# Attention scores in 64x64 tiles of TensorE, four padded head blocks instead of eight, one exponential per 128 tokens

## The chip, the cores and the metric

One Trainium2 chip, one of its NeuronCores. The metric is the device time of one launch in microseconds (us). The kernel before takes 384.48 us, the median of three runs between 384.38 and 385.88.

## The reference

4096 tokens (64 sequences of 64) with 256 features pass through two blocks. First cross-attention: layer norm of x, then q from x, k and v from a context of 64 tokens per sequence, 16 heads of 16 features, scores clipped and masked, softmax, output projection, a scaled and normed residual. Then a feed-forward block with 8-bit activations and ternary weights (256 to 2 x 1024, silu gate, 1024 to 256).

```python
q = proj(hs, Wq, bq, S); k = proj(at, Wk, bk, T); v = proj(at, Wv, bv, T)
scores = jnp.einsum('bhsd,bhtd->bhst', q, k) / scale          # scale = 4
scores = jnp.where(attend, jnp.clip(scores, -50.0, 50.0), -10000.0)
probs = jax.nn.softmax(jnp.clip(scores, -50.0, 50.0), axis=-1)
ctx = jnp.einsum('bhst,bhtd->bhsd', probs, v)
```

## The kernel before

The tokens are worked in 8 groups of 512 (8 sequences), a group in 4 tiles of 128 tokens (two sequences, called e = 0 and 1). Features lie on partitions in KC = 2 chunks c of 128, which is 8 heads each. Step k of the main loop does the attention of group k ("attend"), the feed-forward part of group k - 1 ("feed"), and the first projections of group k + 1 ("ahead"). Step 0 (first_step) has no feed part, steps 1 to 5 are a hardware loop, steps 6, 7 and 8 are written out; step 8 has only the feed part.

Each engine has its own instruction queue, worked strictly in the order of the program, and all orders are written by hand; engines meet at counting semaphores only. TensorE's order in a step is: scores, z_turn (transposes of the quantized feed-forward input z8), x_turn of the next group, gate_value of tile 0, weigh (probabilities times v) of tiles 0 to 2, and so on, down to k_project and v_project of the next group. ScalarE starts a step with the exponentials (exps), then z_evac (it copies the transposed z8 out of PSUM, L812), loads the silu table (L742), and goes on with silu. VectorE starts with feed_quant (zd, zt L1074, z8 L1077), and only then clips the exponentials (clip, L1004). GpSimd starts with the mask bounds and feed_norm (powers, L408), then feed_scales, then clips the last tile (clip_last, L370).

The scores of one tile and one chunk are one unit u = 2t + c: for each of the two sequences one fp32 matmul with kT (128 rows, 64 columns) as the stationary and q_bd as the moving operand (L556). q_bd holds q block-diagonally: for each of the 8 heads of a chunk a copy of 512 tokens in which only the 16 rows of that head are not zero. GpSimd zeroes it once at the start (L420), and the SP queue fills it with 16 DMAs per group (spread_q, L281). A unit fills one of three PSUM banks (bank0 to bank2), which projections and other stages use too, and one exponential of 512 columns (L805) empties it. The same three banks' guards stand in x_turn and weigh. The profile counts two matmul instructions for each fp32 matmul of the program.

In first_step TensorE runs scores unit 0, then x_turn(1), weight_sums (L484) and output_bias (L476), then units 1 to 7 with the q projections of group 1 between. VectorE waits for output_bias (L1196) and then scales and rounds the feed-forward weights (L994, L995), with the clips of group 0 between. Before the loop, VectorE casts and splits w_q, w_k and w_v (L1164, L235), for which q_project(0) waits.

Of the kernel before, what the change touches and what calls it, by code (L numbers as in the profile page):

```python
# [27 lines left out]
P = 128  # L28
# [9 lines left out]
HPC = HEADS // KC  # L38
VS = HD + 1
# [13 lines left out]
SCORE_BANK = (0, 1, 2)  # L53
# [9 lines left out]
def build_program(nc, x, ctxT, maskT, wqT, wkT, wvT, woT, bqc, bkc, bvc, bo, gamma, beta, rscale,  # L63
                  norm_w, wgvT, woutT, ident, out):
    stack = ExitStack()
    with stack:
# [104 lines left out]
        x_early = [[gv_ps[:, i, c, :] for c in range(KC)] for i in (0, 1)]  # L171
# [36 lines left out]
        stood_dve, stood_pool = sem("stood_dve"), sem("stood_pool")  # L208
# [30 lines left out]
        def _(sp):  # L239
# [33 lines left out]
            def spread_q(k, c):  # L273

                sp.wait_ge(q_copied, nth(k, KC, c))
                if c == 0 and starts(k):
                    sp.wait_ge(qbd_zeroed, 1)
                elif c == 0:
                    sp.wait_ge(scores_ready, nth(k - 1, 8, 7))
# [31 lines left out]
        def _(pool):  # L311
# [51 lines left out]
            def clip_last(k):  # L363

                pool.wait_ge(top_ready, nth(k, 1, 0))
                for c in range(KC):
                    pool.wait_ge(exp_done, nth(k, 8, 6 + c))
                    stand()
                    p = probs[:, c * HPC:(c + 1) * HPC, TILES - 1, :]
# [98 lines left out]
        def _(pe):  # L468
# [74 lines left out]
            def scores(k, u):  # L543

                t, c = divmod(u, KC)
                if u == 0:
                    pe.wait_ge(k_copied, nth(k, KC, 1))
                if u < KC:
                    pe.wait_ge(q_spread[c], 16 * HPC * (k + 1))
                if u in (1, 2):  # L550
                    pe.wait_ge(v_copied, nth(k, 2, u - 1))
                if u >= 3:
                    pe.wait_ge(exp_done, nth(k, 8, u - 3))
                for e in range(2):
                    s = 2 * t + e
                    mm = nc.tensor.matmul(bank[SCORE_BANK[u % 3]][e * SEQ:(e + 1) * SEQ, :], kT[:, c, s * SEQ:(s + 1) * SEQ],  # L556
                                          q_bd[:, c, :, s * SEQ:(s + 1) * SEQ], start=True, stop=True)
                mm.then_inc(scores_ready, 1)

            def weigh(k, t, ahead):  # L560
# [6 lines left out]
                if t == 0:  # L567
                    pe.wait_ge(exp_done, nth(k, 8, 7))
                elif t < 3 and ahead:
# [6 lines left out]
                for h in range(HPC):  # L576
                    for c in range(KC):
                        for half in range(2):
                            row = c * SEQ + half * 32
                            mm = nc.tensor.matmul(where[row:row + 32, :, h, :],  # L580
                                                  probs[:, c * HPC + h, t, half * 32:half * 32 + 32],
# [34 lines left out]
            def gate_value(k, t):  # L616
                for half in range(2):
                    if t == 0 and half == 0:
                        pe.wait_ge(z8T_copied, nth(k, 1, 0))

# [23 lines left out]
            def step(k, attend, feed, ahead, far):  # L644
                if attend:
                    for u in range(8):
                        scores(k, u)
# [5 lines left out]
                if feed:  # L653
                    gate_value(k, 0)
# [4 lines left out]
                if feed:  # L659
                    gate_value(k, 1)  # L660
# [3 lines left out]
                if feed:  # L664
                    h_turn(k, 0)
                    gate_value(k, 2)
# [5 lines left out]
                if feed:  # L672
                    h_turn(k, 1)
                    gate_value(k, 3)
# [24 lines left out]
            for c in range(KC):  # L699
                x_turn(0, c, x_early[0][c])  # L700
# [8 lines left out]
            def first_step():  # L709
                for u in range(8):  # L710
# [22 lines left out]
        def _(act):  # L733
# [48 lines left out]
            def k_evac(k, c):  # L782
                act.wait_ge(k_ready, nth(k, KC, c))
                if c == 0 and not starts(k):
                    act.wait_ge(scores_ready, nth(k - 1, 8, 7))
# [14 lines left out]
            def exps(k, u):  # L800
                t, c = divmod(u, KC)
                act.wait_ge(scores_ready, nth(k, 8, u))
                if c == 0 and not starts(k):
# [444 lines left out]
```

## Time and profile before

| what | value |
|---|---|
| median of three runs | 384.48 us (384.38 to 385.88) |
| span of the profiled execution | 383.6 us, which is its own time; 0.9 us less than the median |
| TensorE matmul busy | 312.0 us (81%) |
| VectorE busy | 314.9 us (82%) |
| ScalarE busy | 279.0 us (73%) |
| GpSimd busy | 175.1 us (46%) |
| L556, matmuls of the scores | 57.4 us busy, 256 instructions |
| L805, exponentials | 38.2 us busy, 64 instructions of 597 ns |

How to read it: busy time is an average over a step whose parts have different limits, so an engine at 82% need not be the bound anywhere in particular, and taking work from it need not shorten the step. What counts is the chain of waits, which follows the work that ended last backwards, and the timeline of each engine around the changed instructions. PE is TensorE, DVE VectorE, ACT ScalarE, POOL GpSimd, SP the queue that issues the DMAs.

### The profile page before, as it was taken

Reading aid. Unit: us, or ns where it says so; the run is one execution under the profiler, and the core shown is the slowest. Engines: PE = TensorE matmul, PEld = TensorE weight load, DVE = VectorE, ACT = ScalarE, POOL = GpSimd, SP = SyncE. Lnnn points to the kernel's source line nnn. Section 1 sums busy time; section 2 is a strip of 40 time slices with the busy share of each in tenths; the row PEclk is TensorE's granted clock in tenths of the full one; section 3 lists DMA queues with packets and bytes.
Section 4 is the critical chain, followed back from the end, with each engine's and each line's share of the span. In section 5 each row is a group of like instructions: output and inputs, shape, how many; then the busy total and the mean of one; then the engine's idle time right before and its main releaser. Section 6 shows DMA issues by size and latency. Waiting matters only on the chain.

```text
span 383.6 us, 10474 instructions
## 1 busy us (share of the span) xinstructions
PE 312.0 (81%) x3761; PEld 206.1 (54%) x3784; DVE 314.9 (82%) x736; ACT 279.0 (73%) x423; POOL 175.1 (46%) x281
## 2 busy tenths in 40 slices
PE   0288779799988999899989998999899977823664
PEld 0165366467835684568455855586467634611232
DVE  1997979788988898989898889989698968994672
ACT  2428567689879897979797988888899666711563
POOL 3812615864186517661568056904690372134000
PEclk9999999899999999999999999999999999965975
DMA  7864025000231022302140215011301120000000
GB/s 240 259 238 124 26 48 175 3 4 19 79 114 64 14 82 71 107 6 62 50 155 0 60 49 165 0 51 44 126 3 49 50 68 3 29 15 14 1 29 27
DMA packets 23337, 26.12 MB, mean 68 GB/s; under 512 B 3984, under 2 KB 18960, under 8 KB 23056
## 3 DMA queue, kind: packets, MB, share of 16 engines
q1 hardware_dynamic: 23312, 25.79, 22.0%
q8 instruction: 15, 0.25, 0.3%
q14 instruction: 10, 0.08, 0.1%
HBM read 17.39 MB, written 4.19 MB: 56 GB/s over the span
## 4 chain that ended last, share of the span: by engine, by line
DVE 31%; PE 25%; issue 14%; POOL 14%; ACT 9%; SPq 3%; DMA 2%; ACTq 0%; POOLq 0%; DVEq 0%
PE gv_ps L626 7%; PE bank L600 6%; POOL root L408 5%; DVE x L1046 3%; DVE hmax L1091 3%; PE bank L504 3%; DVE stat L1050 3%; DVE wraw L1089 3%; ACT sg L835 3%; DVE stat L1030 2%; PE ffn_ps L641 2%; SPq L281 2%; POOL rstd L396 2%; PE ffn_ps L635 2%; DVE wraw L1074 2%
## 5 line engine op out<-in xcount | busy, mean ns | idle before, releaser
L626 PE MATMUL gv_ps<-w_gv,z8T 128*128 128x512 bf16 x233 | 59.0, 396 | 8.3 <-ACT z8T L812 5.8
L556 PE MATMUL bank<-q_bd,kT 128*64 128x512 f32 x256 | 57.4, 596 | 1.3 <-DMA q_bd<-qT 1.3
L1089 DVE TENSOR_TENSOR wraw<-gv_ps,sg 128x512 f32<-128x512 f32 x64 | 41.3, 682 | 12.1 <-PE gv_ps L626 6.2
L840 ACT ACTIVATE wraw<-wraw,hq 128x1024 f32<-128x1024 f32 x32 | 36.8, 1149 | 19.6 <-DVE hq L1098 19.6
L805 ACT ACTIVATE probs<-bank 128x512 f32<-128x512 f32 x64 | 38.2, 597 | 14.7 <-PE bank L556 14.4
L835 ACT ACTIVATE sg<-gv_ps,cg 128x512 f32<-128x512 f32 x64 | 40.4, 679 | 3.3 <-PE gv_ps L626 3.2
L353 POOL TENSOR_TENSOR hd<-hm,cgo 128x1 f32<-128x1 f32 x32 | 7.0, 218 | 75.3 <-DVE hm L1096 75.3
L626 PEld LDWEIGHTS gv_ps<-w_gv,z8T 128*128 128x128 bf16 x256 | 23.6, 101 | 32.9 <-issue 7.0
L1091 DVE TENSOR_REDUCE hmax<-wraw 128x1 f32<-128x1024 f32 x32 | 39.0, 1220 | 1.1
L641 PE MATMUL ffn_ps<-w_out,h8T 128*128 128x256 bf16 x256 | 35.9, 287 | 3.3 <-ACT h8T L845 3.3
L845 ACT ACTIVATE h8T<-ffn_ps 128x1024 bf16<-128x1024 bf16 x32 | 32.7, 1021 | 7.7 <-PE ffn_ps L635 7.7
L556 PEld LDWEIGHTS bank<-q_bd,kT 128*64 128x64 f32 x256 | 17.4, 136 | 33.8 <-issue 26.7
L641 PEld LDWEIGHTS ffn_ps<-w_out,h8T 128*128 128x128 bf16 x256 | 25.4, 102 | 12.8 <-ACT h8T L845 4.0
L1103 DVE TENSOR_SCALAR h<-wraw 128x1024 bf16<-128x1024 f32 x32 | 24.9, 778 | 8.8 <-ACT wraw L840 8.8
L580 PE MATMUL bank<-v_bd,probs 128*32 128x34 f32 x2048 | 24.5, 198 | 8.6 <-issue 4.2
L600 PE MATMUL bank<-w_o,avT 128*128 128x256 f32 x128 | 30.5, 382 | 0.0
L635 PE MATMUL ffn_ps<-eye,h 128*128 128x128 bf16 x256 | 20.1, 222 | 12.8 <-DVE h L1103 7.9
L580 PEld LDWEIGHTS bank<-v_bd,probs 128*32 128x32 f32 x2048 | 21.3, 109 | 16.9 <-issue 9.2
L235 POOL TENSOR_TENSOR ctx_low<-ctx_t,ctx_high 128x512 fp32r<-128x512 f32 x14 | 19.0, 1377 | 23.8 <-ACT ctx_high L774 23.8
L635 PEld LDWEIGHTS ffn_ps<-eye,h 128*128 128x128 bf16 x256 | 15.6, 99 | 20.6 <-DVE h L1103 17.3
L600 PEld LDWEIGHTS bank<-w_o,avT 128*128 128x128 f32 x128 | 23.6, 190 | 3.1
L387 POOL TENSOR_TENSOR xb<-xb,beta_b 128x256 f32<-128x256 f32 x32 | 25.1, 815 | 0.0
(130 smaller groups left out, 720.4 us busy)
## 6 DMA issues: line engine op xcount, KB each, us to landing
x_t<-x SPq DMA_DIRECT2D x8, 512.0 KB, 3.7
ctx_t<-ctxT SPq DMA_DIRECT2D x16, 256.0 KB, 3.9
xb<-x SPq DMA_DIRECT2D x8, 512.0 KB, 4.9
q_bd<-qT SPq DMA_DIRECT2D x128, 32.0 KB, 1.9
y_out<-wraw SPq DMA_DIRECT2D x32, 128.0 KB, 1.7
wraw<-wgvT SPq DMA_DIRECT2D x2, 1024.0 KB, 9.3
wraw<-woutT SPq DMA_DIRECT2D x1, 1024.0 KB, 13.2
w_q<-wqT SPq DMA_DIRECT2D x1, 256.0 KB, 3.4
```

The source lines that it names most:

```text
L556: mm = nc.tensor.matmul(bank[SCORE_BANK[u % 3]][e * SEQ:(e + 1) * SEQ, :], kT[:, c, s * SEQ:(s + 1) * SEQ], q_bd[:, c, :, s * SEQ:(s + 1) ...
L580: mm = nc.tensor.matmul(where[row:row + 32, :, h, :], probs[:, c * HPC + h, t, half * 32:half * 32 + 32], v_bd[:, t, c * HPC + h, :], star ...
L600: mm = nc.tensor.matmul(bank[O_BANK[half]][:, j * D:(j + 1) * D], avT[:, t, c, :], w_o[:, c, :], start=c == 0, stop=c == KC - 1)
L626: mm = nc.tensor.matmul(gv_ps[:, half, part, :], z8T[:, i, t * P:(t + 1) * P], w_gv8[:, i, at:at + GROUP], start=i == 0, stop=i == KC - 1)
L635: mm = nc.tensor.transpose(ffn16[:, i * P:(i + 1) * P], h8[:, t % 2, i * P:(i + 1) * P], eye16[:, :])
L641: mm = nc.tensor.matmul(ffn_ps[:, 0:D], h8T[:, i, :], w_out8[:, i, :], start=i == 0, stop=i == HC - 1)
L805: nc.scalar.activation(probs[:, c * HPC:(c + 1) * HPC, t, :], bank[SCORE_BANK[u % 3]][:, :].rearrange("p (h s) -> p h s", s=SEQ), ACT.Exp, ...
L835: nc.scalar.activation(sg[:, half, :], gv_ps[:, half, 1, :], ACT.Silu, scale=cg[:, t:t + 1]).then_inc(silu_ready, 1)
L840: nc.scalar.activation(ht[:, t % 2, :], h_t[:, t % 2, :, :].rearrange("p a b -> p (a b)"), ACT.Copy, bias=ROUND, scale=hq[:, t % 2:t % 2 + ...
L845: nc.scalar.activation(h8T[:, :, :].rearrange("p c n -> p (c n)"), ffn16, ACT.Copy).then_inc(h8T_copied, 1)
L1089: nc.vector.tensor_tensor(h_t[:, b, half, :], gv_ps[:, half, 0, :], sg[:, half, :], ALU.mult).then_inc(h_ready, 1)
L1091: nc.vector.tensor_reduce(hmax[:, b:b + 1], h_t[:, b, :, :], AX.XY, ALU.max, apply_absolute_value=True).then_inc(hmax_ready, 1)
```

## The change

The scores of a 128-token tile become one unit. TensorE is addressed in 64-row by 64-column tiles: rows 0 to 63 and 64 to 127 (four heads each, index r) are separate matmuls, so that the zero padding needs only four blocks (HPR) instead of eight. A tile has 8 matmuls (2 chunks, 2 sequences, 2 row halves) of 64 rows, 64 columns and 256 moving columns, where it had 4 of 128 rows, 64 columns and 512 moving columns. They go to gv_ps, the four PSUM banks of the feed-forward gate: tile t uses the pair gv_ps[:, t % 2], and row half r its own bank. One exponential of 1024 columns empties a pair. probs is laid out by tile, so that it is contiguous. q_bd, and with it the memset at the start, is half as large; the DMAs that fill it are the same in number and size. Scores now wait for both chunks of q_bd at once; their other waits follow the new banks, gate_value waits for the exponentials of tiles 2 and 3, and x_turn and weigh lose waits for exponentials. In first_step, x_turn(1), weight_sums and output_bias move from behind the first of eight units to behind the second of four tiles, and the q projections of group 1 behind all of them; on ScalarE the copies of x_turn(1) move to behind the second exponential, followed directly by ctx_highs(1), and q_evac(1) behind all exponentials.

```diff
+ROWS = 2
+HPR = HPC // ROWS
+HALF = P // ROWS
-        q_bd = sb("q_bd", [P, KC, HPC, GROUP])
+        q_bd = sb("q_bd", [P, KC, HPR, GROUP])
-        probs = sb("probs", [P, HEADS, TILES, SEQ])
+        probs = sb("probs", [P, TILES, ROWS, KC * HPR * SEQ])
...
                 for h in range(HPC):
-                    sp.dma_start(q_bd[HD * h:HD * h + HD, c, h, :],
+                    sp.dma_start(q_bd[HD * h:HD * h + HD, c, h % HPR, :],
...
             def x_turn(k, c, where=None):
-                    pe.wait_ge(exp_done, nth(k - 1, 8, 5 + c))
+                    if c == 0:
+                        pe.wait_ge(v_copied, nth(k - 1, 2, 1))
+                    else:
+                        pe.wait_ge(k_copied, nth(k - 1, KC, 1))
...
-            def scores(k, u):
-
-                t, c = divmod(u, KC)
-                if u == 0:
+            def scores(k, t):
+
+                if t == 0:
                     pe.wait_ge(k_copied, nth(k, KC, 1))
-                if u < KC:
-                    pe.wait_ge(q_spread[c], 16 * HPC * (k + 1))
-                if u in (1, 2):
-                    pe.wait_ge(v_copied, nth(k, 2, u - 1))
-                if u >= 3:
-                    pe.wait_ge(exp_done, nth(k, 8, u - 3))
-                for e in range(2):
-                    s = 2 * t + e
-                    mm = nc.tensor.matmul(bank[SCORE_BANK[u % 3]][e * SEQ:(e + 1) * SEQ, :], kT[:, c, s * SEQ:(s + 1) * SEQ],
-                                          q_bd[:, c, :, s * SEQ:(s + 1) * SEQ], start=True, stop=True)
+                    for c in range(KC):
+                        pe.wait_ge(q_spread[c], 16 * HPC * (k + 1))
+                if t >= 2:
+                    pe.wait_ge(exp_done, nth(k, TILES, t - 2))
+                elif not starts(k):
+                    pe.wait_ge(h_ready, nth(k - 1, 8, 6 + t))
+                pe.sem_inc(stood_pe, 1)
+                for c in range(KC):
+                    for e in range(2):
+                        s = 2 * t + e
+                        for r in range(ROWS):
+                            mm = nc.tensor.matmul(gv_ps[e * SEQ:(e + 1) * SEQ, t % 2, r, c * HPR * SEQ:(c + 1) * HPR * SEQ],
+                                                  kT[r * HALF:(r + 1) * HALF, c, s * SEQ:(s + 1) * SEQ],
+                                                  q_bd[r * HALF:(r + 1) * HALF, c, :, s * SEQ:(s + 1) * SEQ],
+                                                  start=True, stop=True, tile_position=(r * HALF, e * SEQ))
                 mm.then_inc(scores_ready, 1)
...
             def first_step():
-                for u in range(8):
-                    scores(0, u)
-                    if u == 0:
+                for t in range(TILES):
+                    scores(0, t)
+                    if t == 1:
                         for c in range(KC):
-                            x_turn(1, c, x_early[1][c])
+                            x_turn(1, c)
                         weight_sums()
                         output_bias()
-                    if u in (4, 5):
-                        q_project(1, u - 4, q_early[1][u - 4])
+                pe.wait_ge(exp_done, TILES - 1)
+                for c in range(KC):
+                    q_project(1, c, q_early[1][c])
...
-                nc.scalar.activation(probs[:, c * HPC:(c + 1) * HPC, t, :],
-                                     bank[SCORE_BANK[u % 3]][:, :].rearrange("p (h s) -> p h s", s=SEQ),
+                nc.scalar.activation(probs[:, t, :, :].rearrange("p r n -> p (r n)"),
+                                     gv_ps[:, t % 2, :, :].rearrange("p r n -> p (r n)"),
                                      ACT.Exp, scale=HD ** -0.5).then_inc(exp_done, 1)
```

## Rows read from the trace of the kernel before

**Rows 1.** First line of the page.
```profile
span 383.6 us, 10474 instructions
```
**Rows 2.** Chain of waits, 187 to 192 us (start us, us, what).
```profile
187.07 2.39 POOL root L408
...
191.51 0.70 DVE z L1077
```
**Rows 3.** Timeline of TensorE, 172 to 196 us, step 4.
```profile
172.77 1.89 PE L600 MATMUL bank<-w_o,avT 128*128 128x256 f32 x8
...
184.81 7.09 PE L556 MATMUL bank<-q_bd,kT 128*64 128x512 f32 x32
192.35 0.61 PE L612 MATMUL ffn_ps<-eye,z 128*128 128x128 bf16 x8 [0.46 <-DVE z L1077]
...
194.46 1.67 PE L626 MATMUL gv_ps<-w_gv,z8T 128*128 128x512 bf16 x7 [0.62 <-ACT z8T L812]
```
**Rows 4.** Timeline of ScalarE, 184 to 194 us.
```profile
184.92 1.23 ACT L795 ACTIVATE v_bd<-bank 64x512 f32<-64x512 f32 x2 [0.47 <-PE bank L504]
...
191.95 0.60 ACT L805 ACTIVATE probs<-bank 128x512 f32<-128x512 f32 x1 [0.18 <-PE bank L556]
193.08 1.02 ACT L812 ACTIVATE z8T<-ffn_ps 128x1024 bf16<-128x1024 bf16 x1 [0.54 <-PE ffn_ps L612]
```
**Rows 5.** Timeline of GpSimd at the start, 8 to 41 us.
```profile
8.37 6.92 POOL L420 MEMSET q_bd<- 128x8192 f32 x1
15.23 1.91 POOL L421 MEMSET v_bd<- 128x2176 f32 x1
...
36.17 4.38 POOL L235 TENSOR_TENSOR xhT_low<-xhT,xhT_high 128x512 fp32r<-128x512 f32 x2 [9.10 <-ACT xhT_high L766]
```
**Rows 6.** Timeline of VectorE at the start, 10 to 50 us.
```profile
10.43 7.16 DVE L1164 CAST w_q_high<-w_q 128x256 fp32r<-128x256 f32 x2 [4.00 <-DMA w_v<-wvT]
...
34.62 0.42 DVE L1196 TENSOR_TENSOR bo_b<-ffn_ps,bo_b 128x256 f32<-128x256 f32 x1 [1.78 <-PE ffn_ps L476]
...
37.24 2.18 DVE L995 TENSOR_SCALAR wraw<-wraw 128x2048 f32<-128x2048 f32 x1
...
48.09 1.23 DVE L995 TENSOR_SCALAR wraw<-wraw 128x2048 f32<-128x2048 f32 x1
49.24 0.75 DVE L1004 TENSOR_SCALAR probs<-probs,top 128x1024 f32<-128x1024 f32 x1
```
**Rows 7.** Chain of waits, last of the q_bd transfers of step 0.
```profile
33.90 1.94 DMA q_bd<-qT
```
**Rows 8.** Timeline of TensorE, 31 to 40 us, step 0.
```profile
31.16 1.08 PE L556 MATMUL bank<-q_bd,kT 128*64 128x512 f32 x4
32.17 1.09 PE L494 MATMUL gv_ps<-eye,xh 128*128 128x128 f32 x8
33.10 0.51 PE L484 MATMUL ffn_ps<-wsum,ones 128*128 128x2 f32 x4
33.47 1.11 PE L476 MATMUL ffn_ps<-w_o,bv_rep 128*128 128x256 f32 x4
35.89 3.65 PE L556 MATMUL bank<-q_bd,kT 128*64 128x512 f32 x16 [1.31 <-DMA q_bd<-qT]
```
**Rows 9.** Timeline of TensorE, 72 to 73 us, step 1.
```profile
72.47 0.97 PE L612 MATMUL ffn_ps<-eye,z 128*128 128x128 bf16 x8 [2.06 <-DVE z L1077]
```
**Rows 10.** Windows: length, busy us of PE, PEld, DVE, ACT, POOL, PEclk, DMA, GB/s.
```profile
72.50:76.00 3.50, 3.28 (x18) 2.84 (x20) 3.34 (x10) 2.41 (x3) 2.85 (x3) 0.51 0.02 5
```
**Rows 11.** Timeline of VectorE, step 1: the quantized input.
```profile
71.63 0.69 DVE L1077 TENSOR_SCALAR z<-wraw 128x1024 bf16<-128x1024 f32 x1
```
**Rows 12.** Chain of waits, the same instruction in steps 2 and 3, and step 8's gate.
```profile
111.94 0.71 DVE z L1077
...
151.72 0.70 DVE z L1077
...
352.53 3.21 PE gv_ps L626 x7
```

More of the change, by code:

```diff
@@ L169, in build_program @@
         ffn_ps = stack.enter_context(nc.psum_tensor("ffn_ps", [P, GROUP], F32))
-        x_early = [[gv_ps[:, i, c, :] for c in range(KC)] for i in (0, 1)]
+        x_early = [gv_ps[:, 0, c, :] for c in range(KC)]
         q_early = [[gv_ps[:, i, c, :] for c in range(KC)] for i in (1, 0)]
@@ L566, in weigh @@
                     pe.wait_ge(last_probs_ready, nth(k, 2, 1))
-                if t == 0:
-                    pe.wait_ge(exp_done, nth(k, 8, 7))
-                elif t < 3 and ahead:
+                if 0 < t < 3 and ahead:
                     pe.wait_ge(xT_copied, nth(k + 1, KC, t - 1))
@@ L614, in z_turn, with gate_value @@
                 mm.then_inc(z8T_ready, 1)
-            def gate_value(k, t):
+            def gate_value(k, t, attend):
                 for half in range(2):
@@ L619, in gate_value @@
                         pe.wait_ge(z8T_copied, nth(k, 1, 0))
+                    if t == 0 and attend:
+                        pe.wait_ge(exp_done, nth(k, TILES, 2 + half))
                     n = 2 * t + half - 2
@@ L653, in step @@
                 if feed:
-                    gate_value(k, 0)
+                    gate_value(k, 0, attend)
                 if attend:
@@ L659, in step @@
                 if feed:
-                    gate_value(k, 1)
+                    gate_value(k, 1, attend)
                 if attend:
@@ L665, in step @@
                     h_turn(k, 0)
-                    gate_value(k, 2)
+                    gate_value(k, 2, attend)
                     down(k, 0)
@@ L673, in step @@
                     h_turn(k, 1)
-                    gate_value(k, 3)
+                    gate_value(k, 3, attend)
                     down(k, 1)
@@ L699, in _ @@
             for c in range(KC):
-                x_turn(0, c, x_early[0][c])
+                x_turn(0, c, x_early[c])
             pe.wait_ge(w_split, 3 * KC)
@@ L798, in v_evac, with exps @@
                 ins.then_inc(v_copied, 1)
[L800 to L803, printed above, removed]
+            def exps(k, t):
+                act.wait_ge(scores_ready, nth(k, TILES, t))
+                if not starts(k):
                     act.wait_ge(weighed, nth(k - 1, TILES, t))
-                nc.scalar.activation(probs[:, c * HPC:(c + 1) * HPC, t, :],
-                                     bank[SCORE_BANK[u % 3]][:, :].rearrange("p (h s) -> p h s", s=SEQ),
+                nc.scalar.activation(probs[:, t, :, :].rearrange("p r n -> p (r n)"),
+                                     gv_ps[:, t % 2, :, :].rearrange("p r n -> p (r n)"),
                                      ACT.Exp, scale=HD ** -0.5).then_inc(exp_done, 1)
@@ L855, in step @@
                 if attend:
-                    for u in range(8):
-                        exps(k, u)
+                    for t in range(TILES):
+                        exps(k, t)
                 if feed:
@@ L912, in _ @@
             for c in range(KC):
-                x_evac(0, c, x_early[0][c])
+                x_evac(0, c, x_early[c])
             x_highs(0)
@@ L925, in first_step @@
             def first_step():
-                for u in range(8):
-                    exps(0, u)
-                    if u == 0:
+                for t in range(TILES):
+                    exps(0, t)
+                    if t == 1:
                         for c in range(KC):
-                            x_evac(1, c, x_early[1][c])
+                            x_evac(1, c)
                         x_highs(1)
-                    if u == 3:
                         ctx_highs(1)
-                    if u in (5, 6):
-                        q_evac(1, u - 5, q_early[1][u - 5])
+                for c in range(KC):
+                    q_evac(1, c, q_early[1][c])
                 for part in range(KC + 1):
```

22 lines of the change are left out of this document (11 added, 11 removed).

## The prediction

> **What bounds the kernel now.** I read the page's first line for the span [rows 1], then the chain of waits, then each engine's timeline around the changed instructions. The chain in the middle of a step does not run through the scores. It runs through GpSimd's powers and VectorE's quantization, which end with z8 at 191.51 + 0.70 = 192.21 [rows 2]. TensorE has by then finished the step's scores and stood 0.46 us waiting for z8 before z_turn starts at 192.35 [rows 3]. ScalarE's last exponential ends at 191.95 + 0.60 = 192.55, and z_evac, the next in its queue, starts at 193.08, released by z_turn and not by the exponentials [rows 4]. So in a loop step the scores and their exponentials, though they are the second largest item of TensorE, fill time that a different chain sets, with 0.46 us to spare on TensorE and 0.54 on ScalarE. VectorE and GpSimd clip only after feed_quant and feed_scales, so earlier exponentials don't move the clips either.
>
> The start differs. VectorE's first weight cast is issued at 10.43, and the two casts of w_q take 7.16 us together: they end at 17.59, just after GpSimd's memsets of q_bd (8.37 to 15.29) and of v_bd (to 17.14) are over [rows 5, 6]. q_project, its copy, and 16 DMAs of q_bd follow one another, and the last lands at 33.90 + 1.94 = 35.84 [rows 7]. From 34.62, when output_bias is there, until the last clip ends at 49.99, VectorE works almost without a pause [rows 6], and what follows in step 0 hangs on it.
>
> **The change part by part.**
>
> *Scores.* In step 0, 16 recorded matmuls of 512 columns take 3.65 us, 0.22 each [rows 8], as long as one of 256 columns in the output projection (8 in 1.89, about 0.22 with its tail taken off) [rows 3]. At the same time per column one of 512 columns would need 0.43: two ran at once, one per sequence, in the two column halves. A tile (8 recorded) costs about 1.72 us. The new tile has 16 recorded matmuls of 256 columns, 0.215 each. With four at once it costs 0.86 us, with two at once (the row halves one after the other) 1.72. No row shows row halves; column tiles overlap in the nearest rows, so I take 0.86 and keep 1.72 as the end. The Trainium skill, "TensorE: Matmul & The Clock Gate", Part 3, "Measured speedup vs the span model", says that row and column tiles compose and that a pack takes about one matmul's time plus a few ns per tile; by it the tile costs 0.86, while carrying the row of two at once over unchanged gives 1.72, and only the start's sum would change, by 1.7 us. No run here shows row halves yet.
>
> *Exponentials.* One of 1024 columns from PSUM takes 1.02 (z_evac has that shape) against 2 x 0.60 [rows 4]. Four follow v_evac's end (184.92 + 1.23 = 186.15): they end near 190.2 instead of 192.55. TensorE runs tiles 0 and 1 from 184.8 to 186.5, tile 2 after the first exponential (187.2), tile 3 after the second, and is done near 189.0. Both gains end at z_turn, which still waits for z8 until 192.35: worth nothing in steps 1 to 7. Below nothing: TensorE's pause before z_turn grows from 0.46 to about 3.3 us.
>
> *What the pause costs.* Step 1 shows it. There TensorE stood still for 2.06 us before z_turn [rows 9], and the granted clock was 0.51 from 72.5 to 76.0 [rows 10], the 1.2 GHz level. z_turn took 0.97 instead of 0.61. From z8 to z8, step 1 took 111.94 - 71.63 = 40.31 us and step 2 151.72 - 111.94 = 39.78 [rows 11, 12]: a price of 0.53 us. With a pause of 3.3 us I expect the lower level in most of steps 2 to 7, somewhere between the end of the scores and gate_value. If it falls on gate_value (1.67 at full rate, 3.21 for the same seven recorded instructions in step 8 at the lower one [rows 3, 12]) silu and the hidden product come up to 1.2 us late. Ends per step 0 and 1.2; I take 0.55, the row's, so 6 x 0.55 = 3.3 us. Step 1 pays its price already. The skill's rule in the same page, "Why this matters for your kernels", is that idle gaps between bursts put the engine back to half rate; it speaks against this change, and the trace agrees, at 2.06 us.
>
> *Memset.* q_bd halves: 6.92 becomes 3.46. The cast waits for both memsets, so casts, q_project and the DMAs come 3.46 us earlier: the last transfer lands at 32.38.
>
> *Order in step 0.* Scores of tile 0 now need both chunks, so TensorE, done with v_project at 31.16 - 3.46 = 27.70 [rows 8], stands until 32.4. Then two tiles (1.72), x_turn (0.93), weight_sums (0.37) and output_bias (1.11) [rows 8] must run before VectorE can start: 32.4 + 4.13 = 36.5, against 34.58 now. That is +1.9 us, with the memset's gain already inside: before, x_turn and the sums ran while the second chunk was under way, and now they are queued behind it. The 4.7 us standstill before it should also bring the lower clock; if it lasts as long as the 3.5 us of rows 10, half of them is lost, +1.7. Sum +3.6. Ends: +1.9 (full clock, four at once) and +6.5 (two at once at the lower clock). The memset's gain alone would be -3.46, which is no end, because output_bias cannot come earlier than the transfers allow.
>
> *At nothing:* the clips (same 1024 elements, now contiguous, behind feed_quant; if they grew, silu's idle VectorE time after them would hide it); clip_last, whose first half now waits for the last exponential (190.2, GpSimd is busy with powers and scales until about 193); ctx_highs and q_evac in step 0, ahead of need because VectorE holds the end; gate_value's new waits, met before z_evac; h_ready, met in the step before; SP's queue, unchanged in order and length.
>
> *Sum.* Span 383.6 + 3.6 + 3.3 = 390.5. The span is 0.9 below the median of 384.48, so 391.4 us, 1.8% slower.
>
> **The rivals.**
>
> *The clock price is hidden in the loop.* Step 1's excess could have another cause, since it is the loop's first pass. Then only the start counts, +1.9 to +3.6: 386.4 to 388.1, about 387.3. Against it: z_turn, which is on the chain, took 0.97 there [rows 9] against 0.61 [rows 3].
>
> *Row halves run one after the other.* Then tiles keep 1.72 us, no pause grows in the loop, and the start pays 1.72 more than its +1.9 to +3.6: about 389. For it: nothing in this trace overlaps in rows.
>
> *Faster, through VectorE and GpSimd.* In step 0 a rounding pass of VectorE takes 2.18 us beside GpSimd's splits (4.38 for two) and 1.23 alone [rows 5, 6]. Two such passes and two stretched clips cost about 4.0 us. If the new order puts the splits beside waits instead, VectorE's stretch shrinks by that. With the start's least loss, 384.5 + 1.9 - 4.0 = 382.4. It decides from the point where the splits start after the second rounding pass, or end before the first; I expect them about 1 us after output_bias, as now (36.17 against 34.62).
>
> **How the numbers follow.** Forecast 0.56, hidden clock price 0.20, row halves in turn 0.14, faster 0.10. 0.5% is 1.9 us, about what a measurement here tells from no change. Faster: 0.08, from the last. Within 0.5% (382.6 to 386.4): 0.08 of the second case, 0.02 each of forecast and last, 0.12. Slower: 0.80. The range reaches from the second case's low end, 386.2, to 396.5: the start at +5 with 1.2 in each of six steps.
>
> **What would show it.** Right: a cast of w_q that ends near 14; output_bias near 38; one exponential of 1.02; a granted clock of 0.5 around z_turn in most steps; z8 to z8 near 40.3. Wrong: z8 to z8 below 39.78, VectorE's weight chain starting before 34.62, or a clock of 1.00 across z_turn.

## The result, and the profile after

The changed kernel takes 394.28 us, the median of four runs between 394.02 and 394.70; the kernel before took 384.47 beside it (384.38 to 385.88). The ratio is 1.0246, with a 95% interval of 1.0223 to 1.0269: 2.5% slower. The forecast was 391.4, with a range to 396.5. The profiled execution took 394.70; the first line of its page gives a span 9.3 us longer than that of [rows 1]:

```profile
span 392.9 us, 10990 instructions
```

I compared the two kernels by one mark, the end of VectorE's z8 in each step (L1077 before, L1086 after), which the chain of waits runs through [rows 2, 11, 12]. A period is the time from this mark to the next one, and the tail is what follows the last mark. The shift is the time after minus the time before at the mark itself.

| us | step 1 | 2 | 3 | 4 | 5 | 6 | 7 | 8 (tail) |
|---|---|---|---|---|---|---|---|---|
| z8 ends, before | 72.33 | 112.63 | 152.42 | 192.21 | 232.00 | 271.88 | 310.98 | 349.85 |
| z8 ends, after | 77.06 | 118.13 | 158.40 | 198.75 | 239.34 | 279.19 | 319.77 | 360.31 |
| shift | +4.74 | +5.50 | +5.99 | +6.55 | +7.33 | +7.31 | +8.79 | +10.46 |
| period, before | 40.30 | 39.79 | 39.79 | 39.80 | 39.88 | 39.10 | 38.87 | 33.75 |
| period, after | 41.07 | 40.27 | 40.35 | 40.59 | 39.85 | 40.58 | 40.54 | 32.59 |

Of the 9.3 us, 4.74 are there before the loop's first mark, 5.72 come in the seven periods, and the tail gives 1.16 back.

TensorE's timeline in step 0, step 1 (beside [rows 9]), step 4 (beside [rows 3]) and step 5. Columns: start us, us, engine, line, operation, out<-in, tile, shape, count, and in brackets the idle time before it and what ended it:

```profile
32.47 3.27 PE L563 MATMUL gv_ps<-q_bd,kT 64*64 64x256 f32 x32 [4.11 <-DMA q_bd<-qT]
35.66 1.42 PE L499 MATMUL bank<-eye,xh 128*128 128x128 f32 x8
...
37.28 1.11 PE L478 MATMUL ffn_ps<-w_o,bv_rep 128*128 128x256 f32 x4
38.32 1.96 PE L563 MATMUL gv_ps<-q_bd,kT 64*64 64x256 f32 x32
...
77.21 0.94 PE L620 MATMUL ffn_ps<-eye,z 128*128 128x128 bf16 x8 [4.59 <-DVE z L1086]
...
191.36 1.96 PE L563 MATMUL gv_ps<-q_bd,kT 64*64 64x256 f32 x32
193.90 2.01 PE L563 MATMUL gv_ps<-q_bd,kT 64*64 64x256 f32 x32 [0.58 <-ACT probs L815]
198.90 0.61 PE L620 MATMUL ffn_ps<-eye,z 128*128 128x128 bf16 x8 [2.99 <-DVE z L1086]
...
200.88 3.22 PE L636 MATMUL gv_ps<-w_gv,z8T 128*128 128x512 bf16 x8 [0.46 <-ACT z8T L822]
...
239.48 0.61 PE L620 MATMUL ffn_ps<-eye,z 128*128 128x128 bf16 x8 [3.01 <-DVE z L1086]
...
241.47 1.89 PE L636 MATMUL gv_ps<-w_gv,z8T 128*128 128x512 bf16 x8 [0.50 <-ACT z8T L822]
```

Two tiles of scores in a row take 1.96 us at the full clock: the work is done in half the time, as planned. TensorE then stands 2.99 us until z8, where it stood 0.46 before. In step 1, where it had stood 2.06 before, it now stands 4.59. In step 4 the gate's first eight matmuls take 3.22 us; in step 5, after a pause just as long, they take 1.89. ScalarE's timeline in step 4 (beside [rows 4]):

```profile
192.73 1.94 ACT L815 ACTIVATE probs<-gv_ps 128x1024 f32<-128x1024 f32 x2
195.12 1.94 ACT L815 ACTIVATE probs<-gv_ps 128x1024 f32<-128x1024 f32 x2 [0.46 <-PE gv_ps L563]
199.62 1.02 ACT L822 ACTIVATE z8T<-ffn_ps 128x1024 bf16<-128x1024 bf16 x1 [2.56 <-PE ffn_ps L620]
```

The exponentials end at 197.06 and ScalarE, too, waits for z_turn. The windows view shows the clock. Columns: window, length, then busy us (with counts) of PE, PEld, DVE, ACT and POOL, the granted clock PEclk as a share of 2.4 GHz, DMA share, GB/s. The first two stretches are in step 0, then one each in steps 1 to 6:

```profile
32.96:36.37 3.41, 3.41 (x32) 2.21 (x25) 0.00 (x0) 1.62 (x2) 0.00 (x0) 0.50 0.74 251
46.61:60.26 13.65, 9.16 (x271) 7.90 (x272) 10.96 (x23) 6.39 (x6) 1.74 (x5) 0.50 0.14 34
77.33:80.74 3.41, 3.41 (x19) 2.68 (x18) 3.25 (x10) 2.45 (x3) 2.76 (x3) 0.50 0.00 0
118.29:121.70 3.41, 3.41 (x19) 2.75 (x20) 3.25 (x9) 2.27 (x2) 2.87 (x3) 0.50 0.93 308
159.25:162.66 3.41, 3.41 (x14) 1.78 (x13) 2.87 (x11) 3.08 (x4) 2.28 (x2) 0.50 0.92 313
200.21:203.62 3.41, 2.95 (x9) 1.02 (x8) 2.86 (x10) 2.50 (x4) 1.67 (x2) 0.50 0.83 234
239.34:243.40 4.06, 3.42 (x36) 2.10 (x40) 3.68 (x11) 3.16 (x5) 2.94 (x5) 1.00 0.97 316
278.72:282.13 3.41, 2.79 (x17) 2.63 (x18) 2.46 (x4) 1.73 (x2) 3.23 (x5) 0.50 0.76 249
```

0.50 is the 1.2 GHz level. It is granted near the end of the pause, between 0.62 us before z_turn starts (step 6) and 1.31 us after (step 4), in every one of these steps but step 5, whose stretch stays at 1.00 and whose period, 39.85, is the only one that equals the one before (39.88).

The start, first on VectorE (beside [rows 6]):

```profile
9.58 4.40 DVE L1173 CAST w_q_high<-w_q 128x256 fp32r<-128x256 f32 x2 [3.35 <-DMA w_v<-wvT]
...
38.43 0.42 DVE L1205 TENSOR_TENSOR bo_b<-ffn_ps,bo_b 128x256 f32<-128x256 f32 x1 [9.21 <-PE ffn_ps L478]
...
41.33 2.39 DVE L1003 TENSOR_SCALAR wraw<-wraw,winv 128x2048 f32<-128x2048 f32 x1
43.75 2.19 DVE L1004 TENSOR_SCALAR wraw<-wraw 128x2048 f32<-128x2048 f32 x1
...
53.41 0.25 DVE L1020 RECIPROCAL zr<-bank 128x16 f32<-128x16 f32 x1
...
60.80 0.76 DVE L1033 TENSOR_TENSOR d_t<-bank,bo_b 128x256 f32<-128x256 f32 x2 [2.59 <-PE bank L608]
```

Then GpSimd's timeline (beside [rows 5]):

```profile
8.17 3.51 POOL L422 MEMSET q_bd<- 128x4096 f32 x1
...
38.89 2.49 POOL L237 TENSOR_TENSOR xhT_low<-xhT,xhT_high 128x512 fp32r<-128x512 f32 x2 [15.44 <-ACT xhT_high L777]
```

And the chain of waits, with the last transfer of q_bd (beside [rows 7]):

```profile
30.28 1.94 DMA q_bd<-qT
```

The casts end 3.6 us earlier (13.98 against 17.59) and q_bd is there at 32.22 instead of 35.84. But output_bias comes 3.81 us later (38.43 against 34.62), because it is now queued behind two tiles that wait for q_bd. VectorE stands 9.21 us before it. Further on, the two instructions on VectorE that correspond to 53.41 and 60.80, in the kernel before:

```profile
49.90 0.25 DVE L1011 RECIPROCAL zr<-bank 128x16 f32<-128x16 f32 x1
...
56.05 0.76 DVE L1024 TENSOR_TENSOR d_t<-bank,bo_b 128x256 f32<-128x256 f32 x2 [0.69 <-PE bank L600]
```

The first comes 3.51 us later in the changed kernel and the second 4.75: VectorE waits 2.59 us for TensorE's output projection, which runs in the second stretch at 0.50, where it waited 0.69.

### The profile page after: what moved, and what is told of

Read it like the earlier page. It is cut to its first block, busy times and chain, and to the rows that moved or that the text cites. A ratio compares the mean times of both kernels' runs of the same rounds, so it can differ in the third digit from the quotient of the medians.

```text
span 392.9 us, 10990 instructions
## 1 busy us (share of the span) xinstructions
PE 303.2 (77%) x4040; PEld 216.6 (55%) x4040; DVE 310.6 (79%) x736; ACT 274.5 (70%) x391; POOL 169.6 (43%) x281
## 3 DMA queue, kind: packets, MB, share of 16 engines
HBM read 17.39 MB, written 4.19 MB: 55 GB/s over the span
## 4 chain that ended last, share of the span: by engine, by line
PE 31%; DVE 25%; POOL 19%; issue 13%; ACT 5%; SPq 3%; DMA 2%; POOLq 0%; DVEq 0%; ACTq 0%
PE gv_ps L636 8%; PE bank L608 7%; POOL root L410 5%; PE bank L509 4%; DVE x L1055 3%; DVE stat L1059 3%; PE ffn_ps L651 2%; DVE stat L1039 2%; PE bank L588 2%; SPq L283 2%; POOL rstd L398 2%; PE ffn_ps L645 2%; DVE hmax L1100 2%; POOL probs L372 2%; POOL xhT_low L237 2%
## 5 line engine op out<-in xcount | busy, mean ns | idle before, releaser
L636 PE MATMUL gv_ps<-w_gv,z8T 128*128 128x512 bf16 x256 | 69.6, 421 | 3.2 <-ACT z8T L822 3.2
L636 PEld LDWEIGHTS gv_ps<-w_gv,z8T 128*128 128x128 bf16 x256 | 25.3, 106 | 35.0 <-issue 12.2
L563 PE MATMUL gv_ps<-q_bd,kT 64*64 64x256 f32 x512 | 33.0, 396 | 8.1 <-DMA q_bd<-qT 4.1
L855 ACT ACTIVATE h8T<-ffn_ps 128x1024 bf16<-128x1024 bf16 x32 | 32.8, 1024 | 7.7 <-PE ffn_ps L645 7.6
L815 ACT ACTIVATE probs<-gv_ps 128x1024 f32<-128x1024 f32 x32 | 31.1, 1022 | 7.4 <-PE gv_ps L563 7.3
L588 PE MATMUL bank<-v_bd,probs 128*32 128x34 f32 x2048 | 26.0, 206 | 13.0 <-issue 5.1
L588 PEld LDWEIGHTS bank<-v_bd,probs 128*32 128x32 f32 x2048 | 22.9, 117 | 21.3 <-issue 12.1
L822 ACT ACTIVATE z8T<-ffn_ps 128x1024 bf16<-128x1024 bf16 x8 | 8.2, 1023 | 32.7 <-PE ffn_ps L620 32.7
L620 PE MATMUL ffn_ps<-eye,z 128*128 128x128 bf16 x64 | 6.8, 271 | 31.2 <-DVE z L1086 31.2
L563 PEld LDWEIGHTS gv_ps<-q_bd,kT 64*64 64x64 f32 x512 | 19.4, 136 | 18.8 <-issue 13.4
L1112 DVE TENSOR_SCALAR h<-wraw 128x1024 bf16<-128x1024 f32 x32 | 23.1, 722 | 8.3 <-ACT wraw L850 8.3
```

What stands on the lines that cost most here:

```text
L563: mm = nc.tensor.matmul(gv_ps[e * SEQ:(e + 1) * SEQ, t % 2, r, c * HPR * SEQ:(c + 1) * HPR * SEQ], kT[r * HALF:(r + 1) * HALF, c, s * SEQ: ...
L588: mm = nc.tensor.matmul(where[row:row + 32, :, h, :], probs[:, t, h // HPR, at:at + 32], v_bd[:, t, c * HPC + h, :], start=True, stop=True ...
L636: mm = nc.tensor.matmul(gv_ps[:, half, part, :], z8T[:, i, t * P:(t + 1) * P], w_gv8[:, i, at:at + GROUP], start=i == 0, stop=i == KC - 1)
L815: nc.scalar.activation(probs[:, t, :, :].rearrange("p r n -> p (r n)"), gv_ps[:, t % 2, :, :].rearrange("p r n -> p (r n)"), ACT.Exp, scal ...
L855: nc.scalar.activation(h8T[:, :, :].rearrange("p c n -> p (c n)"), ffn16, ACT.Copy).then_inc(h8T_copied, 1)
```

## The experiments

The theory was that the loop's loss is the clock's alone and that the start loses by the order and, in a smaller part, by the clock. The rivals were that the smaller matmuls, the other banks or the new waits cost something themselves, and that the start's loss is the order alone. Each experiment was timed beside the kernel before, which took 384.07 to 385.26 in these series; the ratios are to it. A difference to the changed kernel's 394.28, which comes from another series, carries that spread of about 1 us. Marks and periods are those of one profiled execution per kernel, which lay up to 1.7 us from the median (388.56 against 387.01 with the pause filled, 379.98 against 381.63 with the split memset).

### The pause filled

The changed kernel with 12 matmuls behind the scores of steps 1 to 7, into a free bank that nobody reads:

```diff
+            def fill(n, where):
+                for _ in range(n):
+                    nc.tensor.matmul(where, w_q2[0][:, 0, 0:P], w_q2[0][:, :, :].rearrange("p c n -> p (c n)"), start=True, stop=True)
...
+                    if feed:
+                        fill(12, bank[0][:, :])
```

> The changed kernel with 12 matmuls of 512 columns (about 0.22 us each, 2.6 us in all, their result is never read) behind the scores of steps 1 to 7, in TensorE's pause before z_turn. Clock theory (the loop's loss is the lower clock after that pause): the granted clock stays 1.00 through z_turn in steps 2 to 5, z8 to z8 falls from 40.3-40.6 to 39.8, steps 1, 6 and 7 lose their excess of 0.7 to 1.7 too, and the kernel takes 394.3 - 4.5 = 389.8 us (388.5 to 391). Rival (the 64x64 tiles, the shared gate banks or their new waits cost the time themselves): z8 to z8 stays at 40.3 to 40.6 and the time at 394 or a little above.

Measured: 387.01, ratio 1.0054 (1.0029 to 1.0080). The periods are 39.82, 39.81, 39.79, 39.80, 39.87, 39.11 and 38.29, those of before in steps 2 to 6, where that one had no drop near its mark; steps 1 and 7 are 0.48 and 0.58 shorter. TensorE's timeline and a window of step 4:

```profile
191.06 2.01 PE L563 MATMUL gv_ps<-q_bd,kT 64*64 64x256 f32 x32 [0.58 <-ACT probs L821]
193.00 3.01 PE L656 MATMUL bank<-w_q_high 128*128 128x512 f32 x12
196.08 0.61 PE L620 MATMUL ffn_ps<-eye,z 128*128 128x128 bf16 x8
```

```profile
195.90:200.30 4.40, 3.62 (x70) 2.41 (x74) 3.86 (x13) 3.47 (x5) 2.98 (x5) 1.00 0.94 301
```

Work that computes nothing gives back 7.3 us (394.28 - 387.01). The shift is 4.19 at the first mark and 3.71 to 3.74 at the next six: nothing is lost in the loop once the clock stays up, so neither tiles, banks nor waits cost anything there. More came back than expected. Step 1's own drop, which the kernel before has too, is 0.48 of it. The 0.58 in step 7 and the 0.54 in step 0, which this edit doesn't touch (first mark 76.52 against 77.06), aren't explained.

### The scores halved in the kernel before

The same pause without any of the change: the scores stream 256 of 512 columns, in the old units and banks; those of four of the eight heads of a chunk are left out.

```diff
-                    mm = nc.tensor.matmul(bank[SCORE_BANK[u % 3]][e * SEQ:(e + 1) * SEQ, :], kT[:, c, s * SEQ:(s + 1) * SEQ],
-                                          q_bd[:, c, :, s * SEQ:(s + 1) * SEQ], start=True, stop=True)
+                    mm = nc.tensor.matmul(bank[SCORE_BANK[u % 3]][e * SEQ:(e + 1) * SEQ, 0:GROUP // 2], kT[:, c, s * SEQ:(s + 1) * SEQ],
+                                          q_bd[:, c, 0:HPC // 2, s * SEQ:(s + 1) * SEQ], start=True, stop=True)
```

> The kernel before with each score matmul streaming only 256 of its 512 columns (the scores of heads 4 to 7 of a chunk are left out, the exponentials read what stood in the bank). Nothing else changes: no 64-row tiles, banks and waits as before. Clock theory: TensorE ends the scores about 3 us earlier, pauses before z_turn, falls to the lower clock in most of steps 2 to 7, and the kernel gets slower by 2 to 6 us although it does less: about 388. Rival (the loop's loss comes from the tiles or banks of the change): 384.5 or less, z8 to z8 at 39.8.

Measured: 389.04, ratio 1.0111 (1.0036 to 1.0185): less work, and slower. TensorE before z_turn in step 4, and the windows of steps 2 and 3 and of the stretch behind step 3's mark:

```profile
194.03 0.61 PE L612 MATMUL ffn_ps<-eye,z 128*128 128x128 bf16 x8 [2.92 <-DVE z L1077]
```

```profile
113.77:153.57 39.80, 34.52 (x469) 24.30 (x472) 35.36 (x89) 33.49 (x53) 21.25 (x36) 1.00 0.22 66
153.57:193.89 40.32, 35.89 (x469) 25.59 (x472) 34.72 (x89) 33.90 (x53) 21.41 (x36) 0.96 0.21 64
153.71:157.12 3.41, 3.18 (x18) 2.78 (x20) 3.25 (x8) 2.25 (x2) 2.89 (x3) 0.50 0.98 322
```

Step 2 has no drop and takes 39.80; step 3 has one and takes 40.32. Within one kernel, the drop is the difference.

This can be counted over all traces. The changed kernel, this one, and the kernels below with only the start filled, with a second memset and with the old order all stand 2.9 to 3.2 us before z_turn in steps 2 to 7. In 23 of these 30 pauses the clock fell near the mark. The seven kernels that stand 0.62 us or less there show no such drop in 42.

### The halved scores, filled

To rule out that the narrower streaming itself cost this, the same kernel with 12 unread matmuls.

```diff
+                    if feed:
+                        pe.wait_ge(h_ready, nth(k - 1, 8, 7))
+                        fill(12, gv_ps[:, 1, 1, :])
```

> The kernel before with the scores streaming 256 of 512 columns (389.04 alone; it leaves out the scores of four of the eight heads of each chunk), and 12 unread matmuls of 512 columns behind the scores in steps 1 to 7. Theory, the half-column kernel was slower only because TensorE's pause let the granted clock fall: with the pause filled no stretch at 0.51 in steps 2 to 7, periods back to 39.8, and 384 or, as step 1's own stretch goes too, 383.5. Rival, the streaming itself, or bank timing, made it slower: stays near 389.

Measured: 383.89, ratio 1.0005 (0.9979 to 1.0031). Windows of steps 2 and 3:

```profile
111.68:151.47 39.79, 37.41 (x482) 26.46 (x484) 35.38 (x88) 33.45 (x53) 21.25 (x36) 1.00 0.21 64
151.47:191.26 39.79, 37.42 (x482) 26.50 (x484) 35.35 (x88) 33.47 (x53) 21.24 (x36) 1.00 0.22 67
```

The periods are 39.80, 39.78, 39.79, 39.78, 39.87, 39.09 and 38.28. Half of the streaming taken out of the scores is worth nothing in the loop, with either kernel.

### Only the start filled

In the changed kernel, unread matmuls in step 0 alone: 18 before the scores, and 8, 6 and 8 before weigh of tiles 0, 2 and 3.

```diff
+                pe.wait_ge(k_copied, KC)
+                fill(18, bank[0][:, :])
                 for t in range(TILES):
                     scores(0, t)
...
+                pe.wait_ge(exp_done, TILES)
                 for t in range(TILES):
+                    fill((8, 0, 6, 8)[t], gv_ps[:, 1, 1, :])
                     weigh(0, t, False)
```

> The changed kernel with such unread matmuls only in step 0: 18 in TensorE's wait before the scores, and 8, 6 and 8 before weigh of tiles 0, 2 and 3. The order stays that of the change. It weighs the two parts of the start's loss (first z8 4.7 us later than before): if the lower clock has a part of its own, the granted clock stays 1.00 to 60 us, the bias addition comes 1.7 us earlier (36.7) and the first z8 1.5 to 2.5 us earlier (74.6 to 75.5), 392.3 us; if it is the order alone, first z8 stays near 77 and the time at 394.

Measured: 388.50, ratio 1.0102 (1.0055 to 1.0150), 5.8 us below the changed kernel and well below what was expected. The window that was at 0.50 in the changed kernel, and TensorE's output projection:

```profile
46.60:60.30 13.70, 11.72 (x199) 9.38 (x190) 11.73 (x29) 6.85 (x8) 3.46 (x7) 1.00 0.12 30
```

```profile
55.24 3.62 PE L608 MATMUL bank<-w_o,avT 128*128 128x256 f32 x16
```

Output_bias comes at 36.72 instead of 38.43 (1.71, the first stretch's share) and the first mark at 73.45 instead of 77.06, so holding the clock in the start is worth 3.6 us at this mark, not the 1.7 of the prediction. The mark is then 1.12 behind the kernel before (72.33), which is what the new order costs less what the memset gains. The rest of the 5.8 is in the loop, whose drops fell otherwise.

### A second memset

The changed kernel with q_bd's old zeroing time restored by a second memset of 4096 columns.

```diff
+        spare = sb("spare", [P, KC, HPR, GROUP])
...
+            nc.gpsimd.memset(spare[:, :, :, :], 0.0).then_inc(pool_set, 1)
```

> The changed kernel with a second memset on GpSimd, of a spare tensor of the same 4096 columns, right behind that of q_bd, so that the memsets are as long as in the kernel before. If the first weight cast waits for the memsets to end and all of the start hangs on it: the first casts end 3.5 us later (near 17.4), the bias addition and first z8 come 3.5 us later, and the kernel takes about 397.7 us (396.5 to 398.5). Rival (the cast waits only for the memset of q_bd, or the start has slack): 394.3 to 395.

Measured: 397.89, ratio 1.0339 (1.0274 to 1.0405), 3.6 us above the changed kernel. VectorE's timeline:

```profile
10.11 7.06 DVE L1175 CAST w_q_high<-w_q 128x256 fp32r<-128x256 f32 x2 [3.99 <-DMA w_v<-wvT]
```

The casts end at 17.17 and the last transfer lands at 35.52, 3.2 and 3.3 us later than in the changed kernel. Output_bias came 4.24 later (42.67) and the first mark only 2.72 later (79.78), where 3.5 was expected of both; the rest of the 3.6 lies in the loop and tail, so that the match of the total is in part luck. The shorter memset gains about 3 us, and it is not what slowed the kernel.

### The memset's gain without the change

The kernel before, whose second chunk of q_bd is zeroed behind the weight casts:

```diff
-            nc.gpsimd.memset(q_bd[:, :, :, :], 0.0).then_inc(qbd_zeroed, 1)
+            nc.gpsimd.memset(q_bd[:, 0, :, :], 0.0).then_inc(qbd_zeroed, 1)
...
+            pool.wait_ge(w_high, 3 * KC)
+            nc.gpsimd.memset(q_bd[:, 1, :, :], 0.0).then_inc(qbd_zeroed, 1)
```

> The kernel before with its memset of q_bd in two halves: chunk 0 where it was, chunk 1 only after VectorE's six weight casts. Same memset work, same q_bd, scores and order as before. If what delays the start is that the first cast stands behind GpSimd's memsets, the cast ends 3.4 us earlier and all that follows too: first z8 near 68.9, 381.1 us (380.5 to 382). If the start has slack elsewhere: 384.5.

Measured: 381.63, ratio 0.9919 (0.9893 to 0.9946). TensorE's timeline and the window of step 1:

```profile
69.48 0.61 PE L614 MATMUL ffn_ps<-eye,z 128*128 128x128 bf16 x8 [2.06 <-DVE z L1079]
```

```profile
69.33:109.12 39.79, 37.35 (x469) 24.98 (x472) 35.35 (x89) 33.97 (x53) 21.24 (x36) 1.00 0.12 33
```

The gain is there in the old order: the first mark is at 69.33, 3.00 us ahead of the kernel before, where 3.4 was expected. And step 1 stood for the same 2.06 us as in [rows 9], but this time the clock stayed at 1.00 and the step took 39.79: the price that I had read off step 1 is not fixed to that step.

### The old order in the start

The changed kernel with the sums, output_bias and x_turn(1) ahead of the scores of step 0.

```diff
+                weight_sums()
+                output_bias()
+                for c in range(KC):
+                    x_turn(1, c)
                 for t in range(TILES):
                     scores(0, t)
-                    if t == 1:
-                        for c in range(KC):
-                            x_turn(1, c)
-                        weight_sums()
-                        output_bias()
```

> The changed kernel with weight_sums, output_bias and x_turn(1) put ahead of the scores of step 0 on TensorE, so that they do not stand behind the wait for the second chunk of q_bd. Order theory: VectorE's bias addition starts near 30.7 instead of 38.4, the end of step 0 moves by nearly as much, first z8 from 77.1 to about 70, and the time from 394.3 to about 387 (385.5 to 389). Rival (the start is late because of the lower clock and the scores themselves): the bias addition moves but the clips then wait for the exponentials, which start no earlier than before, and the time falls by less than 3 us.

Measured: 390.30, ratio 1.0142 (1.0076 to 1.0207), 3.3 us above what was expected. VectorE's and TensorE's timelines, and the window from step 1's mark to step 2's:

```profile
31.53 0.42 DVE L1204 TENSOR_TENSOR bo_b<-ffn_ps,bo_b 128x256 f32<-128x256 f32 x1 [1.67 <-PE ffn_ps L478]
```

```profile
41.38 1.19 PE L509 MATMUL gv_ps<-xhT_high,w_q_high 128*128 128x512 f32 x2 [4.72 <-POOL xhT_low L237]
```

```profile
71.58:113.53 41.95, 35.99 (x501) 26.59 (x504) 35.18 (x88) 33.99 (x49) 21.30 (x36) 0.94 0.11 33
```

Output_bias comes 6.9 us earlier and the first mark 5.5 us earlier (71.58). Not all of that is the order alone: step 0 has one stretch at 0.50 here, 39.38 to 46.20, where the changed kernel has two of 17 us together. About half of the miss is there (71.58, where 70 was expected); the other half is in the loop, whose seven periods are 1.3 us longer than the changed kernel's although the pauses are as long. Step 1 had a stretch at 0.50 twice as long (70.10 to 76.92) and took 41.95, and steps 4 and 5 took 41.12 and 41.22. TensorE's new wait of 4.72 us for GpSimd's split shows what this edit leaves open: ScalarE still copies the moved x_turn only behind its second exponential.

### Both undone: order and pause

The fill of steps 1 to 7, with x_turn(1) into two free gate banks, then sums and output_bias, then the scores; ScalarE copies x_turn(1) before its exponentials.

```diff
+                for c in range(KC):
+                    x_turn(1, c, x_next[c])
+                weight_sums()
+                output_bias()
                 for t in range(TILES):
                     scores(0, t)
...
+                for c in range(KC):
+                    x_evac(1, c, x_next[c])
+                x_highs(1)
                 for t in range(TILES):
                     exps(0, t)
...
+                ctx_highs(1)
```

> The changed kernel with both repairs: the 12 matmuls of the first experiment behind the scores of steps 1 to 7, and in step 0 x_turn(1) (into the two gate banks that the scores of tile 1 use later), weight_sums and output_bias ahead of the scores, with ScalarE's copies of x_turn(1) ahead of the exponentials and ctx_highs(1) behind them. If the whole loss is order in step 0 plus the lower clock, nothing of the change itself costs time and the halved memset remains as a gain: bias addition near 31.5, first z8 near 69.5 against 72.3 in the kernel before, every step at 39.8, and 384.5 - 2.8 = 381.7 us (380.5 to 383). Rival (the tiles, banks or layout cost something of their own): 384.5 or more.

Measured: 380.55, ratio 0.9893 (0.9859 to 0.9927). The first mark, on VectorE's timeline:

```profile
68.08 0.69 DVE L1093 TENSOR_SCALAR z<-wraw 128x1024 bf16<-128x1024 f32 x1
```

It ends 3.56 us ahead of the kernel before (68.77 against 72.33); the memset's gain alone was 3.00. Periods 2 to 6 are those of before. Step 1 takes 40.09, 0.3 more than the others although its clock stays at 1.00, which isn't explained; step 7 takes 38.27 instead of 38.87 and the tail 32.31 instead of 33.75.

The start's +4.74 can be put together from three runs: 3.6 for the clock (only the start filled), and 1.12 that was left then, which is an order that costs about 4.1 less the memset's 3.00. That the three add up like this is worked out, not shown by a run of its own; this kernel has no filling in step 0 and still two stretches at 0.50 there, of 3.4 us each.

### The best version, and the same without the tiles

The last one with VectorE's third rounding pass behind the attention's normalising in step 0 (and ScalarE's part of it, weight_ints, behind two of its copies), and 30 unread matmuls before step 8's z_turn:

```diff
+                if feed and not attend:
+                    fill(30, bank[0][:, :])
...
-                weight_quant(2)
                 clip(0, range(3, 4))
                 for t in range(TILES):
                     normalise(0, t)
                 ahead_stats(2)
+                weight_quant(2)
```

> The version with both repairs, and two more steps that the traces suggest: VectorE's rounding of the last third of the feed-forward weights moves behind the attention's normalising in step 0, into its wait for the output projection, and 30 unread matmuls stand before step 8's z_turn, where the kernel before falls to the lower clock. Expected: first z8 near 67.5, the last step 1 to 2 us shorter, 378 us (376.5 to 380.5). If the weights' rounding was not on the path, as the version with the repairs alone, 381 to 382.

Measured: 377.89, ratio 0.9812 (0.9766 to 0.9857). Then the kernel before with the split memset and these two edits, and with no 64-row tiles:

> The kernel before, with no 64-row tiles, with q_bd zeroed in two halves (381.63 alone), VectorE's rounding passes moved behind the first clips and 30 unread matmuls before step 8's z_turn (these two together took 380.55 to 377.89 in the tile kernel). Theory, the 64-row tiles and the single exponential buy nothing themselves, and the best version so far owes its time to the start and to the clock of the tail: 378 to 379, z8 of step 1 at 68 to 69, periods 39.8, tail near 31. Rival, the tiles do contribute (shorter exponentials in the start, earlier clips): 380.5 or more, with z8 of step 1 a microsecond or more later than in the best tile version (67.63).

Measured: 379.48, ratio 0.9897 (0.9858 to 0.9935), between the two expectations. The windows of step 1 and of the tail, in the best version:

```profile
67.63:108.40 40.77, 37.94 (x513) 28.54 (x516) 34.86 (x88) 33.89 (x49) 21.47 (x36) 0.96 0.12 32
345.35:376.20 30.85, 17.18 (x103) 9.07 (x104) 16.00 (x29) 16.48 (x22) 1.03 (x7) 0.81 0.05 17
```

and without the tiles:

```profile
68.91:108.99 40.08, 38.45 (x469) 26.18 (x472) 34.64 (x89) 34.22 (x53) 21.41 (x36) 0.96 0.12 33
346.00:377.10 31.10, 17.89 (x102) 9.58 (x104) 15.98 (x29) 16.60 (x22) 1.03 (x7) 0.81 0.05 18
```

Both are shorter in the tail (30.88 and 31.15, against 33.75 before; 32.31 without the 30 matmuls, both in the kernel with the two repairs and in that with the split memset alone), and both beat the two kernels of the comparison. In the profiled executions the tiles' version is 1.28 us ahead at the first mark (67.63 against 68.91) and loses 0.70 of it in step 1. The two were not timed in one series: between the medians lie 1.6 us, between the ratios 0.85%, about 3 us, and between the profiled spans 0.9. Whether the tiles have any part in that, or only the order of the start, stays open.

## Why the prediction was right, and where it was not

The sign and the places were right, and the time lies in the range, 2.9 us above the forecast: the span was to grow by 6.9 and grew by 9.3. By its steps:

**What bounds the step: right.** The gains of scores and exponentials end at z8. The filled kernel keeps 39.8, and so does the halved one where its clock doesn't fall.

**Scores and exponentials: right.** Two tiles take 1.96 us together with their tail, so a tile takes the 0.86 that I took, and four matmuls run at once; the rival with row halves in turn is out. An exponential takes 1.02 (a pair 1.94). The pause is 2.99 where 3.3 was forecast. The rule in the Trainium skill, "TensorE: Matmul & The Clock Gate", Part 3, that row and column tiles compose, agrees with the 1.96.

**The pause's price: the mechanism right, the size off.** Steps 2 to 7 were to cost 0.55 each, 3.3 together. They cost 0.48, 0.56, 0.79, -0.03, 1.48 and 1.67, which is 4.95. In steps 2 to 5 that is 1.80 instead of 2.2; what was mis-sized is steps 6 and 7, with 3.15 instead of 1.1. The step that failed besides is "Step 1 pays its price already": step 1's pause grew too, from 2.06 to 4.59, and it paid 0.77 more. The split memset shows that its price can vanish with the pause as it was.

The row's 0.53 was one of several prices, which vary with the place of the drop. In steps 2 to 5 the five kernels with the long pause have 13 drops of the same length, 3.41 us. Ordered by where they begin, and priced against the period of the kernel before in that step:

| drop begins | drops | price, us |
|---|---|---|
| 0.64 and 0.42 us ahead of the mark | 2 | 0.38 and 0.26 |
| 0.14 to 0.49 behind it | 4 | 0.48 to 0.52 |
| 0.78 to 1.05 behind it | 4 | 0.55 to 0.63 |
| 1.14 to 1.46 behind it | 3 | 0.71 to 0.79 |

The latest of them is step 4 of the changed kernel, where the drop covers the gate (3.22 against 1.89). No experiment moved a drop on purpose, but the order holds over kernels with and without tiles. It doesn't carry over to steps 1 and 6: in step 1 a drop that began 0.27 behind the mark made 41.07 of 39.8 in the changed kernel, and one that began 0.43 behind it made 40.34 with only the start filled; in step 6 one that began 0.47 ahead cost 1.48. Why is open.

Step 7's 1.67 includes a longer time at the lower level: 319.68 to 326.50, and from 346.98 on, against 338.79 on before. The tail's -1.16 was not forecast and not tested; kernels without tiles have tails as short (32.31 with the split memset, 32.75 with the halved scores). Together the loop and the tail cost 4.56 instead of 3.3.

The Trainium skill's rule that idle gaps put the engine back to half rate ("TensorE: Matmul & The Clock Gate", "Why this matters for your kernels") holds for the pauses of six of the seven steps; step 5's 3.01 us at a granted clock of 1.00 goes against it as a certainty.

**The start: the first half right, the second missing.** The cast (end 13.98, forecast "near 14"), the landing (32.22, forecast 32.38) and output_bias (38.43, forecast 36.5 + 1.7) came as worked out: +3.81 against +3.6. What I had not looked for is a second stretch at the lower clock, 46.61 to 60.26, over weigh and the output projection; d_t comes 4.75 us late where the norms ahead of it (53.41 against 49.90) are 3.5 late. Filling step 0 moves the first mark by 3.6. The term to correct is "+1.7", which was right for output_bias (1.71) and too small for the mark. The other term, +1.9, was too large by 0.8 at the mark (1.12 with the start filled), and the two misses partly cancel in the 4.74 against 3.6.

**The rivals.** The hidden clock price is refuted by the filled kernel. The faster case needed GpSimd's splits away from VectorE's rounding passes; they start at 38.89, 0.46 after output_bias, and stretch the first scaling and the first rounding pass (2.39 and 2.19) and two small scalings, where before they stretched two rounding passes and two clips. From output_bias to the end of the last clip VectorE takes 15.07 us instead of 15.37, so 0.3 of the case's 4.0 came true.

**The sums.** Three bounds don't come out of the terms beside them, and nothing hangs on them: the second case's low end is 386.4 and not 386.2, the start at +5 with 1.2 in each of six steps gives 396.7 and not 396.5, and no working leads to the +6.5 of the start.

## What to carry to other kernels

Before shortening an item of an engine, look at what the engine does next: if it then waits for another chain, the gain is zero, and on TensorE the longer pause can lower its clock for the work behind it, which is on the path. Where such a pause can't be removed, unread matmuls in it cost nothing and held the clock here. And an instruction that others wait for (output_bias) shouldn't be queued behind one that waits for a transfer, even when the transfer itself comes earlier.

## What was not expected of the hardware

- The same pause does not always lower the clock: 2.06 us before z_turn gave 0.51 in [rows 9, 10] and 1.00 in the kernel with the split memset; 2.99 gave 0.50 in step 4 and 3.01 gave 1.00 in step 5. What decides between them stays open.
- The price of a drop ranges from 0.26 us (step 3 of the kernel with a second memset, 40.05 against 39.79) to 2.15 for one of twice the length (41.95).
- Taking half of the columns from the scores made the kernel before 1.1% slower (0.4 to 1.9%).
- The kernel with the old order in the start took 39.82 in step 6 without a drop near its mark, where others take 39.1; this was not explained.
